# Routed experts in tiles of 128 rows with all weights resident, and a zero fill moved to ScalarE's queue

### What is the reference?

```python
x = x + tanh(g_xattn[0]) * L0_xattn(layernorm(x), ctx)          # 16 heads
x = x + tanh(g_ffn[0])   * L0_ffn(layernorm(x))                 # 8 experts of 128
x = x + tanh(g_xattn[1]) * L1_xattn(layernorm(x), ctx)
x = x + tanh(g_ffn[1])   * L1_ffn(layernorm(x))

def L1_ffn(x):
    probs = softmax(x @ w_router.T)
    vals, idx = top_k(probs, 2)
    gates = sum(one_hot(idx, 8) * vals[..., None], axis=-2)
    acc = gelu(x @ Ws1.T + bs1) @ Ws2.T + bs2                   # shared expert
    h = gelu(einsum('btd,efd->btef', x, W1) + b1)
    y = einsum('btef,edf->bted', h, W2) + b2
    return SCALE * (acc + einsum('bted,bte->btd', y, gates))
```

### What does the change do?

- `TILE` goes from 256 to 128, so `NRT` from 39 to 71. The weights of all 8 experts are loaded once, 2 MB each, into one buffer; TensorE addresses a tile's expert by a register that it loads from memory for each tile, and ScalarE addresses the bias in the same way.
- A tile has 4 units of two hidden blocks. One PSUM bank holds a unit (2 x 128 columns). ScalarE makes four GELUs of 128 columns for each unit, VectorE one subtraction of 256 columns. The hidden matmuls stream 128 columns instead of 256; the projections still stream 256.
- The rows of a tile are fetched on ScalarE's queue; the transposes of the next tile move from the third block to the first unit.
- In `ffn0` the fill of `sorted` is issued from ScalarE's queue before its loop, and no longer from SyncE's.
- In `attention` the row factors come first and the constant rows of `k_st` are set one buffer at a time behind them; TensorE no longer waits for them at the start.

```diff
-TILE = 256
+TILE = 128
 NRT = (2 * TOK + E * (TILE - 1)) // TILE
@@ attention, sync
-                    sp.wait_ge(consts, 2)
+                    sp.wait_ge(consts, 1)
                     keep(gr, 0)
                     place_q(gr)
                     keep(gr, 1)
                     place_k(gr)
                     if masked:
                         load_ctx((0, 1))
+                    sp.wait_ge(consts, 2)
@@ attention, tensor
-                pe.wait_ge(consts, 2)
                 drive(nc.tensor, project, both)
@@ attention, vector
-                for i in range(2):
-                    nc.vector.memset(k_st[i][KROWS:ROWS], MAX_K).then_inc(consts, 1)
                 row_rstd(nc, dve, k, v_eps, tmp, step, root)
+                nc.vector.memset(k_st[0][KROWS:ROWS], MAX_K).then_inc(consts, 1)
...
                     for half in range(2):
                         v_low(gr, half)
+                    nc.vector.memset(k_st[1][KROWS:ROWS], MAX_K).then_inc(consts, 1)
@@ ffn0, sync
-                sp.wait_ge(blank_done, 2)
-                sp.dma_start(t["sorted"].rearrange("(n p) r -> p n r", p=P),
-                             blank[:].unsqueeze(1).to_broadcast([P, NRT * TILE // P, ROW])).then_inc(fill_sent, 16)
@@ ffn0, scalar
+                act.wait_ge(blank_done, 2)
+                act.dma_start(t["sorted"].rearrange("(n p) r -> p n r", p=P),
+                              blank[:].unsqueeze(1).to_broadcast([P, NRT * TILE // P, ROW])).then_inc(fill_sent, 16)
                 drive(nc.scalar, one)
@@ experts
+    UNITS, PER = 4, FC // 4
+    AHEAD, LOW_AT = 2, 1
+    HALF = 2 * KT * FF
-        w1 = [a.sb(f"w1_{i}", [P, 2, KT, FF], F16) for i in range(2)]
-        w2 = [a.sb(f"w2_{i}", [P, 2, FC, D], F16) for i in range(2)]
+        w = a.sb("w", [P, E * 2 * HALF], F16)
+        def expert_of(eng, tl):
+            h, par = tl
+            return eng.value_load(expert_i[0:1, bass.ds(2 * h + par, 1)], min_val=0, max_val=E - 1)
@@ experts, sync
+                for e in range(E):
+                    if e < E - 1:
+                        load(e + 1)
+                    sp.wait_ge(w_in[e], 16)
+                    sp.sem_inc(ready, 1)
@@ experts, tensor
+                def w1(ex, part, kt, f):
+                    return w[:, bass.ds(2 * HALF * ex + part * KT * FF + kt * FF + f * P, P)]
+                def w2(ex, part, f):
+                    return w[:, bass.ds(2 * HALF * ex + HALF + part * FC * D + f * D, D)]
+                def hidden(tl, u, ex):
...
+                    wait_pos(pe, h_hi_done, n - UNITS + 1)
                     rhs = [(xt_hi[par][:, kt, :], xt_lo[par][:, kt, :]) for kt in range(KT)]
+                    for i in range(PER):
+                        f = PER * u + i
+                        lhs = [(w1(ex, 0, kt, f), w1(ex, 1, kt, f)) for kt in range(KT)]
+                        mm = pair_product(nc, hid[u][:, i * TILE:(i + 1) * TILE], lhs, rhs, True, True)
+                    mm.then_inc(h_full, 1)
+                def project(tl, u, ex):
...
+                    pe.wait_ge(h_done, UNITS * j + u + 1)
+                    for i in range(PER):
+                        f = PER * u + i
+                        lhs = [(h_hi[:, u, i * TILE:(i + 1) * TILE], h_lo[:, u, i * TILE:(i + 1) * TILE])]
+                        last = f == FC - 1
+                        mm = pair_product(nc, out[par][:, 0:D], lhs, [(w2(ex, 0, f), w2(ex, 1, f))], f == 0, last,
+                                          (k.ones[:], b2[:, bass.ds(D * ex, D)]) if last else None)
                     mm.then_inc(used, 1)
+                def both(nxt, cur, far, ex):
                     h, par = cur
+                    if ex is None:
+                        ex = expert_of(nc.tensor, cur)
...
+                    for u in range(UNITS):
+                        if u + AHEAD < UNITS:
+                            hidden(cur, u + AHEAD, ex)
                         elif nxt is not None:
+                            if u + AHEAD == UNITS:
+                                ex_nxt = expert_of(nc.tensor, nxt)
+                            hidden(nxt, u + AHEAD - UNITS, ex_nxt)
+                        if u == 0 and nxt is not None:
                             turn(nxt)
+                        project(cur, u, ex)
@@ experts, scalar
+                def fetch(tl):
...
+                    act.dma_start(xg[par][:], t["sorted"][bass.ds(TILE * j, TILE), :]).then_inc(x_in[par], 16)
+                def gelu(tl, u, ex):
...
                     act.wait_ge(h_full, n + 1)
+                    wait_pos(act, h_done, n - UNITS + 1)
+                    wait_pos(act, used, n - UNITS + 1)
+                    for i in range(PER):
+                        f = PER * u + i
+                        nc.scalar.activation(h_f[:, u, i * TILE:(i + 1) * TILE], hid[u][:, i * TILE:(i + 1) * TILE],
+                                                   ACT.Gelu_apprx_tanh, bias=b1[:, bass.ds(FC * ex + f, 1)])
+                    for i in range(PER):
+                        f = PER * u + i
+                        ins = nc.scalar.activation(h_hi[:, u, i * TILE:(i + 1) * TILE], hid[u][:, i * TILE:(i + 1) * TILE],
+                                                   ACT.Gelu_apprx_tanh, bias=b1[:, bass.ds(FC * ex + f, 1)])
+                    ins.then_inc(h_hi_done, 1)
@@ experts, vector
+                def split(tl, u):
...
+                    nc.vector.tensor_tensor(h_lo[:, u, :], h_f[:, u, :], h_hi[:, u, :], ALU.subtract).then_inc(h_done, 1)
```

More of the change, by code:

```diff
@@ L1660, in experts @@
 def experts(nc, k, t, expert_f, expert_i):
-    QT = TILE // P
-    TURN_AT = 2
-    AHEAD, SLOTS = 2, 4
+    UNITS, PER = 4, FC // 4
+    AHEAD, LOW_AT = 2, 1
+    HALF = 2 * KT * FF
     with ExitStack() as ctx:
         a = Pool_(nc, ctx, "exp")
-        xg = [a.sb(f"xg{i}", [P, QT, ROW], F32) for i in range(2)]
+        xg = [a.sb(f"xg{i}", [P, ROW], F32) for i in range(2)]
         xt_hi, xt_lo = ([a.sb(f"xt_{n}{i}", [P, KT, TILE], F16) for i in range(2)] for n in ("hi", "lo"))
-        w1 = [a.sb(f"w1_{i}", [P, 2, KT, FF], F16) for i in range(2)]
-        w2 = [a.sb(f"w2_{i}", [P, 2, FC, D], F16) for i in range(2)]
[L1672 to L1678, removed]
+        w = a.sb("w", [P, E * 2 * HALF], F16)
+        b1, b2 = a.sb("b1", [P, E * FC], F32), a.sb("b2", [P, E * D], F16)
+        h_f = a.sb("h_f", [P, UNITS, PER * TILE], F32)
+        h_hi, h_lo = (a.sb(n, [P, UNITS, PER * TILE], F16) for n in ("h_hi", "h_lo"))
+        is1, gate = (a.sb(n, [P, 2, 1], F32) for n in ("is1", "gate"))
+        dest = a.sb("dest", [P, 2, 1], U32)
+        y = [a.sb(f"y{i}", [P, D], F32) for i in range(2)]
+        hid = [a.ps(f"hid{i}") for i in range(UNITS)]
         out = [a.ps(f"out{i}") for i in range(2)]
         turned = a.ps("turned")
-        x_in, w1_in, w2_in, b_in = ([a.sem(f"{n}{i}") for i in range(2)] for n in ("x_in", "w1_in", "w2_in", "b_in"))
+        x_in = [a.sem(f"x_in{i}") for i in range(2)]
+        w_in = [a.sem(f"w_in{e}") for e in range(E)]
+        b_in, ready = a.sem("b_in"), a.sem("ready")
         clear, t_full, t_hi, t_done = a.sem("clear"), a.sem("t_full"), a.sem("t_hi"), a.sem("t_done")
@@ L1685, in experts, with drive @@
         g_step, dest_done, sent = a.sem("g_step"), a.sem("dest_done"), a.sem("sent")
[L1687 to L1694, removed]
+        def drive(eng, first, both):
+            ex = first((0, 0))
+            ex = both((0, 1), (0, 0), (1, 1), ex)
+            with eng.Fori(1, NRT // 2 - 1) as h:
+                ex = both((h, 0), (h - 1, 1), (h + 1, 0), None)
+                both((h, 1), (h, 0), (h + 1, 1), ex)
+            h = NRT // 2
+            ex = both((h - 1, 0), (h - 2, 1), (h, 0), None)
+            ex = both((h - 1, 1), (h - 1, 0), None, ex)
+            ex = both((h, 0), (h - 1, 1), None, ex)
+            both(None, (h, 0), None, ex)
+        def expert_of(eng, tl):
+            h, par = tl
+            return eng.value_load(expert_i[0:1, bass.ds(2 * h + par, 1)], min_val=0, max_val=E - 1)
         assert NRT % 2 == 1
@@ L1700, in _ @@
             def _(sp):
[L1701 to L1723, removed]
+                def load(e):
+                    sp.dma_start(w[:, 2 * HALF * e:2 * HALF * (e + 1)],
+                                 t["w_split"][e].rearrange("p w n -> p (w n)")).then_inc(w_in[e], 16)
+                load(0)
+                sp.dma_start(b1[:], t["L1_b1"][0:E].rearrange("e p f -> p e f")).then_inc(b_in, 16)
+                sp.wait_ge(clear, 1)
@@ L1725, in _ @@
+                sp.dma_start(b2[0:2, :].rearrange("s (e d) -> s e d", e=E), t["b2_split"].rearrange("e s d -> s e d"))\
+                    .then_inc(b_in, 16)
+                for e in range(E):
[3 more added lines that the diff above has]
+                    sp.sem_inc(ready, 1)
             @block.gpsimd
             def _(pool):
-                for i in range(2):
-                    ins = nc.gpsimd.memset(b2[i][:], 0.0)
@@ L1729, in _ @@
```

(160 more changed lines are left out.)

16 lines of the change are left out of this document (4 added, 12 removed).

### Where does the old version spend its time?

How to read it: one execution, slowest core, us unless ns; L and a number is a source line. 1 busy time by engine, 2 the same in 40 slices (tenths; PEclk the granted TensorE clock), 3 DMA queues, 4 the chain that set the end, 5 groups by cost and what they waited for, 6 DMA issues and landing times. The chain is left out here.

```text
span 1529.5 us, 39014 instructions
## 1 busy us (share of the span) xinstructions
PE 1306.9 (85%) x13108; PEld 1025.2 (67%) x13108; DVE 932.4 (61%) x2168; ACT 943.9 (62%) x1899; POOL 724.6 (47%) x590
## 2 busy tenths in 40 slices
PE   0598999756899936799988689999799999999997
PEld 0277777553566623677776556666688888888886
DVE  8278888673677753678877675555344444444443
ACT  2277888633777822677767466666466666666664
POOL 6368797621777741667667107710132322223222
PEclk9789999858899977999998589999899999999999
DMA  4356465008110003643452139975778878788782
GB/s 152 83 132 121 83 141 98 18 40 276 36 31 27 27 15 84 107 89 69 84 98 30 56 111 308 317 259 206 253 232 234 238 216 245 222 237 240 223 244 68
DMA packets 119120, 219.86 MB, mean 144 GB/s; under 512 B 19637, under 2 KB 100215, under 8 KB 104312
## 3 DMA queue, kind: packets, MB, share of 16 engines
q1 hardware_dynamic: 101424, 201.48, 46.0%
q0 software_dynamic: 14304, 16.93, 5.9%
q10 hardware_dynamic: 3304, 0.30, 0.2%
HBM read 151.24 MB, written 68.99 MB: 144 GB/s over the span
## 5 line engine op out<-in xcount | busy, mean ns | idle before, releaser
L419 POOL TENSOR_TENSOR att_p_lo<-att_p_f,att_p_hi 128x512 f16<-128x512 f32 x256 | 289.6, 1157 | 103.7 <-ACT att_p_hi L685 102.5
L1737 POOL DMA_INDIRECT out<-exp_y,exp_dest x78 | 125.0, 1603 | 325.4 <-issue 288.7
L1818 ACT ACTIVATE exp_h_f<-exp_hid,exp_b 128x256 f32<-128x256 f32 x312 | 148.1, 475 | 160.5 <-PE exp_hid L250 128.6
L1867 DVE TENSOR_TENSOR exp_h_lo<-exp_h_f,exp_h_hi 128x256 f16<-128x256 f32 x312 | 128.6, 422 | 165.8 <-ACT exp_h_hi L1820 165.8
L684 ACT ACTIVATE att_p_f<-att_score_t 128x512 f32<-128x512 f32 x256 | 156.4, 611 | 60.7 <-PE att_score_t L527 55.8
L782 DVE TENSOR_REDUCE att_neg_mx<-att_score 128x4 f32<-128x512 f32 x256 | 165.7, 677 | 39.8 <-PE att_score L511 39.3
L248 PE MATMUL exp_hid<-exp_xt_hi,exp_w 128*128 128x256 f16 x624 | 170.9, 274 | 2.0 <-DMA exp_w<-w_split 2.0
L249 PE MATMUL exp_hid<-exp_xt_lo,exp_w 128*128 128x256 f16 x624 | 170.9, 274 | 0.0
L250 PE MATMUL exp_hid<-exp_xt_hi,exp_w 128*128 128x256 f16 x624 | 170.8, 274 | 0.0
L248 PE MATMUL exp_out<-exp_w,exp_h_hi 128*128 128x256 f16 x624 | 170.5, 273 | 0.4 <-DVE exp_h_lo L1867 0.4
L250 PE MATMUL exp_out<-exp_w,exp_h_lo 128*128 128x256 f16 x624 | 170.1, 273 | 0.0
(11 more groups left out here) (277 smaller groups left out, 3817.4 us busy)
## 6 DMA issues: line engine op xcount, KB each, us to landing
exp_w<-w_split SPq DMA_DIRECT2D x78, 1024.0 KB, 5.4
qk<-att_qk SPq DMA_DIRECT2D x32, 512.0 KB, 3.2
disp_raw<-L_w SPq DMA_DIRECT2D x16, 1024.0 KB, 8.2
w_split<-disp_cut SPq DMA_DIRECT2D x16, 1024.0 KB, 5.2
early_q_st<-qk SPq DMA_DIRECT2D x96, 128.0 KB, 4.9
att_k_st<-qk SPq DMA_DIRECT2D x48, 256.0 KB, 8.0
sorted<-ffn_blank SPq DMA_DIRECT2D x1, 10140.0 KB, 33.7
exp_xg<-sorted SPq DMA_DIRECT2D x39, 260.0 KB, 3.7
```

Of the source, the lines that this page charges most:

```text
L419: nc.gpsimd.tensor_tensor(p_lo[:, bi % 2, j, :], p_f[:, j, :], p_hi[:, bi % 2, j, :], ALU.subtract).then_inc(plo_done, 1)
L1818: nc.scalar.activation(h_f[:, f % SLOTS, :], hid[f % SLOTS][:, 0:TILE], ACT.Gelu_apprx_tanh, bias=b1[par][:, f:f + 1])
L1867: nc.vector.tensor_tensor(h_lo[:, f % SLOTS, :], h_f[:, f % SLOTS, :], h_hi[:, f % SLOTS, :], ALU.subtract)\
```

### How long did it take before?

| what | value |
|---|---|
| median of 3 runs | 1526.99 us (1525.46 to 1528.93) |
| the profiled execution: its time, its span | 1531.54 us, 1529.5 us |
| PE busy | 1306.9 us (85%) |
| ACT busy | 943.9 us (62%) |
| DVE busy | 932.4 us (61%) |
| POOL busy | 724.6 us (47%) |
| loads of routed weights | 78 of 1024 KB |
| indirect stores of routed results | 78 |

### What did the forecast say?

The prediction took TensorE to bound the experts' loop. From 1527 us it subtracted 2 (experts), 17 (fill) and 11 (constant rows) to reach 1497 us, range 1460 to 1545.

### Faster or slower?

The kernel now needs 10.3% more time.

The changed kernel takes 1684.85 us (median of 4 runs, 1679.19 to 1686.78), the kernel before 1526.22 us beside it: ratio 1.103, 95% interval 1.1 to 1.1061. It is slower by some 159 us.

A forecast was written before the change was run, and what follows sets the result against it.

The forecast's parts named there:

- a tile of 6.1 us: Experts' loop: a 128-row tile takes 6.1 us, 433 us for all 71 against 435, so the experts give about 2 us.
- The hidden matmuls: Experts' loop: 48 matmuls of 128 columns a tile, each 0.054 us, taken as half the distance at 256 columns.
- The register loads: Experts' tiles: listed among ScalarE's extra work without a size of their own; on TensorE only named as a possible stall.
- the case against the forecast: Experts' loop: register loads and address arithmetic stall TensorE and ScalarE; tile 7.1 us, loop 504, kernel 1568 us; slower 0.20.
- The two GELUs of half width: Experts' loop on ScalarE: 16 half-width GELUs a tile at 0.25 to 0.28 us each, 4 to 4.5 us.
- ScalarE did come near TensorE's time: Experts' loop: with narrow GELUs and extra work ScalarE nears TensorE's own time, and TensorE waits for it; within 6.1 us a tile.
- the lighter weight traffic: Experts' weights: traffic falls from 78 MB to 16 MB, but TensorE hardly waited for it.
- The fill and the constant rows: Ahead of the experts: moving the fill saves 17 us with clock recovery, moving the constants in both attentions some 11 us.
- The contrary case: Experts' loop: register loads and address arithmetic stall each tile to 7.1 us, giving a 1568 us kernel; slower had 0.20.

### Why was the prediction wrong?

The forecast was 1497 us, 30 us faster; the kernel takes 1684.85 us, 159 us slower.

**The main cause.** TensorE's register work for the expert's number: with the number and the addresses replaced by constants on TensorE, and everything else left, the kernel took 1583.37 us, 101.5 us less. (With the number still loaded and each tile still waiting for its own expert's weights, but constant addresses, it took 1585.41 us; so the weights' arrival isn't what was saved.) Each tile of 8.72 us asks TensorE's queue for 49 weight addresses. The operation that makes one is recorded at 46 ns, but the weight load behind it starts 96 ns after it, 4.7 us a tile at that distance. On top come three loads of the number in two tiles, and after each no weight load starts for 0.85 to 1.3 us.

Next come 40.3 us on ScalarE, which the constants give on top once they are used there as well (1543.11 us). With that, still 51.8 us are left over the kernel before with only the fill and the constant rows moved (1491.36 us), though its tiles carry 9,984 rows against 9,088. That rest has no run of its own and its cause stays open. In the trace of the run without any register work the next tile's turned rows arrive 0.86 us late in each tile; in every second tile behind the fetch of rows, which now stands in ScalarE's queue and waits, through VectorE, for an earlier tile's results to be stored. And the start is slow: the first transposes start 19.2 us after the shared expert's last hidden matmul (before 13.6 us), and three of the first six tiles take 10 to 15 us.

**The step that failed: a tile of 6.1 us**, some 5.5 us of matmul columns and a little waiting for ScalarE. It measured 8.72 us, and 71 x 2.62 us is 186 us, nearly the whole miss of 188. Two of its terms were too small.

- *The hidden matmuls*, 48 in a tile, forecast 0.054 us apart (half the distance at 256 columns), 2.6 us. That distance is right for the array: with constant addresses they started 0.056 us apart. With register addresses three of them mostly took 0.25 us, 0.083 us each, and on average 0.23 us, which is 3.7 us a tile; only where the queue still had a lead, as right behind projections, did they start 0.056 us apart. Three matmuls need two addresses, and at 96 ns from each to its weight load these take 0.19 of the 0.25 us, where three times 128 columns last 0.17 us. Before, the columns of a matmul lasted 0.11 us and no weight address was made from a register in this loop.
- *The register loads*, named in the case against the forecast and priced at nothing on TensorE in the sum. TensorE's idle time at the gaps behind them is 83.2 us, 1.2 us a tile.

**What held.** The two GELUs of half width were put at 0.25 to 0.28 us each; they took 0.255 us. ScalarE did come near TensorE's time and TensorE did wait for it, but only once TensorE's own register work was gone: with ScalarE's register work alone taken away the kernel still took 1680.02 us. That the lighter weight traffic would give next to nothing fits the trace before, in which TensorE waited 2.0 us for routed weights in all. The fill and the constant rows were put at 28 us; alone they gave 35.9 us (ratio 0.9781, 0.9749 to 0.9812), by the traces the fill about the 17 us forecast and the rows more than the 11 us. The fill still takes 32 us on its own queue, and GpSimd's wait for the late weights fell from 22.9 to 4.7 us. The Trainium skill's page "DMA: Bandwidth & Descriptors", section "Queues, rings and completion order", says that a DMA engine takes turns between queues packet by packet; the trace is in line with it, 4.7 us of wait beside a fill that is still running, though it wasn't followed packet by packet.

**The contrary case was the right one, too small.** It said that register loads and address arithmetic stall each tile on TensorE and ScalarE, with 7.1 us a tile and 1568 us; the tile took 8.72 us, and it got less weight than it should. The addresses could have been counted from the diff: 49 in a tile whose matmuls need 5.5 us.

**Parts don't add.** On TensorE the loads alone (constant addresses) cost 2 us (1585.41 against 1583.37 us) and the addresses alone (the number made from the loop's counter) 26 us (1609.69 us), together 101.5 us; the 26 us are a rough figure, as that run makes fewer addresses (at most 41 a tile in place of 49) and its mean granted clock between 1200 and 1400 us was 0.95, against 0.97 with no register work on TensorE. The gaps and the slower matmuls of the changed kernel's trace had been taken for 110 us of loads and 107 us of addresses; taking both out gave half of that, as the wait for ScalarE stood behind them. A load is nearly free as long as TensorE's queue is ahead: with constant addresses the next weight load started within 0.05 us of each load's start, with register addresses after 0.85 to 1.3 us.

### What carries over to other kernels?

Count what a register-addressed operand asks of the engine's own queue, and set it beside the columns that run meanwhile: here two addresses stretched three matmuls of 128 columns from 0.17 to 0.25 us, and three of 256 columns only from 0.33 to 0.35 us. Before a tile is made smaller, look for what is paid per tile rather than per row (addresses, loads of numbers, hand-offs, fetches); 71 tiles pay it nearly twice as often as 39. And when a change has an unrelated part, run that part alone: here it was a gain of 35.9 us inside a loss of 159.

### What did the runs show of the hardware?

A load of one number into a register on TensorE has a record of 0.30 us (median; some take up to 0.58 us), but the next weight load starts 0.85 to 1.30 us after its start when its address is made from that number. The control instructions between are recorded at 0.02 to 0.15 us each; in a gap of 1.02 us all records together come to 0.61 us, the load's included, so a good part of the gap is in no record. An address made from a register is recorded at 46 ns, and the weight load behind it starts 96 ns after it. ScalarE's loads of the number have records of 0.28 us, the same order.

The profile named ScalarE's GELU as releaser of 99 of the gaps on TensorE (83 us). Yet with ScalarE's register work gone the tile stayed as long (1715 matmuls in 200 us, 1720 in the changed kernel), and with TensorE's gone it was 1.5 us shorter: the name of a releaser at a queue that also runs control instructions is a hint only.
